# A graph network on one core: the edge sort shared with GpSimd, and attention with a kept second operand

## Chip, cores and metric

One core of a Trainium2 chip runs the whole program. The metric is the device time of one execution in microseconds (us). Engines are TensorE (PE; PEld is its loading of weights), VectorE (DVE), ScalarE (ACT), GpSimd (POOL) and SyncE (SP), which here only issues transfers. DVEq, PEq and the like are the sequencers of the engines.

## What is computed

Four layers on a graph of 1024 nodes with 512 features and 17408 edges, each with a residual and a layer norm behind it:

```
x = _layernorm(x + _L0_gnn_ref(x, edge_weight, ...))   # GCN: h = A_norm @ h; h @ W_gcn + b; leaky_relu(h @ W_mlp + b), twice
x = _layernorm(x + _L1_gnn_ref(x, edge_index, ...))    # GAT, 8 heads:
#   Wx = x @ Ws[h] + Wb[h];  s = Wx[v_tgt] @ a_w[h, :d] + Wx[v_src] @ a_w[h, d:] + a_b[h]
#   s = leaky_relu(s, 0.2);  alpha = softmax of s over the edges of a target;  out = sum of alpha * Wx[v_src]
x = _layernorm(x + _L2_gnn_ref(x, edge_attr_4, edge_attr_32, ...))   # gated messages per edge
x = _layernorm(x + _L3_gnn_ref(x, ...))                # x @ wc + mean over edges of (x @ wn)[dst] + bias
```

## The kernel before

The stages run one after the other, each as a block that all engines enter and leave together; between some blocks SyncE clears the semaphores of the last one (`clear_semaphores`). No planner orders anything: each engine runs its own list, in the order written, with waits on semaphores.

**The sort (`order_edges`).** The GCN and the GAT work on dense 1024x1024 matrices, kept in `c.pair` as 64 blocks of 128x128 (weights and counts side by side), and 3 more slots. To build them, the 17408 edges (136 tiles of 128, `TE`) are sorted by their pair of blocks into 200 tiles (`T2`). VectorE counts the edges of each of the 64 keys, then finds the place of every edge in two halves (`digits(n)`, three long operations over 64 keys x 68 tiles, L294, L296, L297, and five small ones). A place is split into a tile (`high`) and a row (`low`). For groups of four tiles (`hot(g)`) VectorE writes one-hot matrices `hot_low` (L310) and `hot_high` (L314, times a code that holds both ends of the edge), ScalarE multiplies a copy by `ratio`, so that it holds the weight (L237), and TensorE adds `hot_low^T @ hot_high` into one PSUM tile `perm_ps` (L367): a sort by matrix product. Three groups fit in the ring (`HR`). Beside this TensorE multiplies the two weights of each GCN layer into one (L344, L350), `keys_ps` gives the key of each sorted tile, SyncE fills the records in HBM with empty ones (L207) and clears `c.pair` (L212), which served as scratch until then.

**The building (`build_adjacency`).** 200 sorted tiles in 50 windows of four. VectorE writes `hot_j` and three of eight `hot_i` of a group, GpSimd the other five (L431), ScalarE weighs them (L445), TensorE multiplies (L530), VectorE adds the window to `c.pair` at the first key of the window (L495). TensorE also multiplies the wide bias `b_wide` by `w_mlp` (L508), VectorE adds it at the end (L501).

**The GCN (`gcn`).** Unchanged. GpSimd scatters the first 96 tiles of records to their places in HBM here (L637).

**The attention (`gat`).** Its second block works on 64 tiles, eight heads for each of eight blocks of 128 targets, all 1024 sources in the free dimension. For tile n, ScalarE writes the slope, 0.2 s + 0.2 t (`slope`, L1018), VectorE takes the larger of it and s + t (L1083) and then mask, logarithm of the edge count and maximum (L1087), ScalarE the exponential (L1025), TensorE eight transposes (`turn`, L1052), ScalarE the copy out of PSUM for six heads (L1032) and VectorE for two (L1095), TensorE the weighted sums (`add_up`, L1063). Once per block VectorE divides (`take_heads`, L1103 to L1105), adds to `c.x` (L1109) and measures for the norm (L548). `z` has four buffers, the transposed probabilities two.

## Time and profile before

| | |
|---|---|
| median of 3 runs | 1506.24 us (1505.31 to 1507.08) |
| the profiled execution, its own time | 1509.6 us |
| its span, first to last instruction | 1507.8 us |
| mean granted clock of TensorE | 0.941 |
| the sort, to its last copy | 4.1 to 172.9 us |
| the building, to its last addition | 175.2 to 299.4 us |
| GCN | 300.8 to 495.9 us |
| attention, edge part | 552.7 to 775.3 us |
| interaction and last layer | from 778.1 us |

Times of rows are counted from the span's start. The durations below are of that one execution. Busy time is not the same as being the limit: in a stage where two engines feed each other, what counts is which of them the other waits for.

### The profile page before, as it was taken

The numbers are of one execution on the slowest core, as the hardware profiler recorded it, in microseconds if no ns is written. First come the engines' busy times: TensorE is split into PE (matmuls) and PEld (weight loads), VectorE is DVE, ScalarE is ACT, GpSimd is POOL, SyncE is SP. The second block draws the span as 40 slices with busy tenths as digits, with TensorE's granted clock in tenths as the row PEclk, the third lists the DMA queues.
The fourth block names the chain that finished last, engine by engine and source line by source line (L and its number), as shares of the span: only waits on it lengthen the run. The fifth ranks groups of instructions, "written<-read, shape, count | busy, mean of one in ns | idle before, by whom it ended". The sixth has DMA issues, their size and how long they took to land. (4 is left out here: it accounts for less than half of the span.)

```text
span 1507.8 us, 22349 instructions
## 1 busy us (share of the span) xinstructions
PE 1367.3 (91%) x6738; PEld 804.4 (53%) x6738; DVE 1111.6 (74%) x1995; ACT 781.6 (52%) x2004; POOL 708.4 (47%) x752
## 2 busy tenths in 40 slices
PE   5779899899999789999967799999999999985998
PEld 2345477744444549999865344444444444433443
DVE  8976489864405379999841699999999999985033
ACT  1245345400000249988734588878888788851100
POOL 0000299717771027100005788888888888830000
PEclk9889999989999789989779899999999999997999
DMA  8993000020000200500013544444444444401001
GB/s 236 61 158 113 1 2 1 1 52 15 15 16 4 112 5 16 83 1 1 1 38 105 186 154 147 143 156 140 151 148 141 158 140 150 146 7 64 1 14 42
DMA packets 100038, 117.82 MB, mean 78 GB/s; under 512 B 50122, under 2 KB 82314, under 8 KB 99922
## 3 DMA queue, kind: packets, MB, share of 16 engines
q1 hardware_dynamic: 83569, 44.83, 16.0%
q0 software_dynamic: 16352, 71.55, 14.7%
q8 instruction: 59, 0.97, 0.3%
q14 instruction: 58, 0.47, 0.1%
HBM read 96.02 MB, written 11.55 MB: 71 GB/s over the span
## 5 line engine op out<-in xcount | busy, mean ns | idle before, releaser
L637 POOL DMA_INDIRECT records<-recs,place_i x136 | 143.5, 1055 | 134.2 <-POOLq L891 55.2
L431 POOL TENSOR_SCALAR hot_i<-iota_row,il 128x128 f32<-128x128 bf16 x125 | 108.1, 882 | 179.9 <-DVE il L453 171.8
L1483 POOL DMA_INDIRECT far<-far_rows,far_node x150 | 167.2, 1115 | 45.7 <-issue 26.2
L1063 PE MATMUL sum_ps<-wx,early_weights 128*128 128x65 f32 x1024 | 137.9, 294 | 13.5 <-DVE early_weights L1095 13.5
L1063 PEld LDWEIGHTS sum_ps<-wx,early_weights 128*128 128x128 f32 x1024 | 135.6, 214 | 15.4 <-DVE early_weights L1095 15.3
L1631 ACT ACTIVATE far<-far,recs 128x128 f32<-128x128 f32 x450 | 138.6, 386 | 0.0
L759 PE MATMUL gcn_ps<-pair,hs 128*128 128x512 f32 x256 | 113.0, 605 | 3.2 <-DVE hs L834 3.2
L367 PE MATMUL perm_ps<-hot_high,hot_low 128*128 128x400 f32 x272 | 95.4, 514 | 18.6 <-ACT hot_high L237 18.6
L1528 PE MATMUL near_ps<-near_parts,hot_t 128*128 x450 | 89.1, 336 | 14.0 <-DVE hot_t L1658 13.9
L1620 ACT ACTIVATE pair<-f_ps,recs 128x256 f32<-128x256 f32 x150 | 72.1, 480 | 51.9 <-PE s_ps L1564 51.9
L530 PE MATMUL built_ps<-hot_i,hot_j 128*128 128x256 f32 x400 | 94.4, 379 | 0.0
L1688 DVE TENSOR_TENSOR pair<-pair,s_ps 128x1024 f32<-128x1024 f32 x75 | 90.6, 1208 | 0.0
L445 ACT ACTIVATE hot_i<-hot_i,w_sorted 128x128 f32<-128x128 f32 x200 | 61.1, 388 | 56.0 <-DVE hot_i L476 56.0
L1564 PE MATMUL f_ps<-w,soft 32*128 32x512 f32 x300 | 85.5, 646 | 3.3 <-DVE soft L1680 3.3
L1564 PE MATMUL s_ps<-w,soft 32*128 32x512 f32 x300 | 85.5, 646 | 0.0
L367 PEld LDWEIGHTS perm_ps<-hot_high,hot_low 128*128 128x128 f32 x272 | 53.1, 196 | 60.5 <-DVE hot_low L310 19.8
L759 PEld LDWEIGHTS gcn_ps<-pair,hs 128*128 128x128 f32 x256 | 49.7, 195 | 65.6 <-issue 61.3
L530 PEld LDWEIGHTS built_ps<-hot_i,hot_j 128*128 128x128 f32 x400 | 75.9, 190 | 15.0
L1052 PE MATMUL turn_ps<-ident,prob 128*128 128x128 f32 x512 | 77.4, 301 | 7.0 <-ACT prob L1025 6.8
L1083 DVE SCALAR_TENSOR_TENSOR z<-s_all,t_j,z 128x1024 f32<-128x1024 f32 x64 | 82.1, 1283 | 1.7 <-ACT z L1018 1.7
L842 DVE SCALAR_TENSOR_TENSOR h<-gcn_out_ps,root_p,bias_gcn 128x512 f32<-128x512 f32 x16 | 12.0, 751 | 96.5 <-PE gcn_out_ps L769 96.5
L237 ACT ACTIVATE hot_high<-hot_high,ratio 128x200 f32<-128x200 f32 x136 | 51.7, 451 | 56.7 <-DVE hot_high L314 56.7
(333 smaller groups left out, 3186.1 us busy)
## 6 DMA issues: line engine op xcount, KB each, us to landing
pair<-zeros SPq DMA_DIRECT2D x1, 8576.0 KB, 49.8
places<-local_rows SPq DMA_DIRECT2D x75, 64.0 KB, 3.8
s_all<-s_rows SPq DMA_DIRECT2D x8, 512.0 KB, 8.0
records<-empty_record SPq DMA_DIRECT2D x1, 2925.0 KB, 61.3
far<-far_rows,far_node POOLq DMA_INDIRECT x150, 4.5
recs<-in_edge_attr SPq DMA_DIRECT2D x1, 2176.0 KB, 26.5
records<-recs,place_i POOLq DMA_INDIRECT x136, 2.2
w_gcn<-in_L_gnn_W_gcn SPq DMA_DIRECT2D x2, 1024.0 KB, 8.0
```

The costliest lines, as they stand in the source:

```text
L367: last = nc.tensor.matmul(perm_ps[:], hot_low[:, g % HR, k, :], hot_high[:, g % HR, k, :, :], start=False, stop=False)
L431: nc.gpsimd.tensor_scalar(hot_i[:, g % 2, k, 1, :], c.iota_row[:], il[:, t + k:t + k + 1], None, ALU.is_equal).then_inc(hot_i_ready, 1)
L530: nc.tensor.matmul(out, hot_j[:, g % 2, k, :], hot_i[:, g % 2, k, :, :], start=False, stop=False)
L637: c.nc.gpsimd.indirect_dma_start(c.rows[:, :], bass.IndirectOffsetOnAxis(ap=c.place_i[:, t:t + 1], axis=0), c.recs[:, t, :], None).then_in ...
L759: last = nc.tensor.matmul(ps[u % 4][:], hs[:, b, f * P:f * P + P], adjacency(c, b, half * FB, FB), start=(b == 0), stop=(b == NB - 1))
L1063: last = nc.tensor.matmul(sum_ps[b % 2][:, h // 4, at:at + DH + 1], prob_t[:, n % PS, k, :], wx[:, k, h, :], start=(k == 0), stop=(k == NB ...
L1083: nc.vector.scalar_tensor_tensor(z[:, n % ZS, :], s_all[:, h, :], t_j[:, h, b:b + 1], z[:, n % ZS, :], ALU.add, ALU.max).then_inc(leaked, 1)
L1483: nc.gpsimd.indirect_dma_start(far[:, u % UNROLL, k, :], None, c.far[:, :], bass.IndirectOffsetOnAxis(ap=far_node[:, t:t + 1], axis=0)) \
L1528: last = nc.tensor.matmul(near_ps[:, k, 0:3 * MUL], hot_t[:, u % 3, k * P:k * P + P], c.near[:, bass.ds(block_of, 1), n, P1_AT:X_AT], star ...
L1564: last = nc.tensor.matmul(to, soft[rows, :], c.w_2[rows, :], start=True, stop=True)
L1631: last = nc.scalar.activation(far[:, r, k, m * MUL:(m + 1) * MUL], far[:, r, k, (4 + m) * MUL:(5 + m) * MUL], ACT.Copy, scale=c.recs[:, u ...
L1688: nc.vector.tensor_tensor(weight[:, b, :, :, :], weight[:, b, :, :, :], s_ps[:].rearrange("p k (a v) -> p k a v", a=4), ALU.mult).then_inc ...
```

## The change

Three places, with the computation kept.

**The sort.** Places are found in four parts of 36, 32, 36 and 32 tiles. Of them 24, 20, 24 and 20 (22 groups, 88 tiles) still go through TensorE. The other 48 tiles GpSimd scatters as pairs (code, weight), 8 bytes per edge, to their places in an array `sorted_pairs` in HBM, which was cleared at the start; SyncE reads it back as `pairs_in`, and VectorE adds it to what TensorE sorted. `c.pair` is cleared in four pieces, since more of it serves as scratch. The bias product and the operations that turn the keys into `first_key` and `slots` come from the building into the sort. The records are filled with empty ones in the building.

**The attention.** t is constant within a softmax, so 0.2 t can be left out on both sides: the larger of s + 0.8 t and 0.2 s. The second operand is then the same for every block of targets. For the even heads it is kept (`s_low`, four heads), for the odd ones ScalarE writes it into `z` each time. The exponential works in place, the copies out of PSUM are all ScalarE's, the addition to `c.x` is GpSimd's, and VectorE measures the block three tiles later. GpSimd's remaining 40 scatters are spread over four blocks of targets.

```diff
+    sorted_pairs = nc.dram_tensor("sorted_pairs", [P * T2, 2], F32, kind="Internal").ap()
...
+        QUARTERS = (0, 36, 68, 104, TE)
+        BY_PE = (6, 5, 6, 5)
+        groups = [QUARTERS[n] // DG + g for n in range(4) for g in range(BY_PE[n])]
+        ready = [sum(BY_PE[0:n]) for n in range(5)]
+        sent = [range(QUARTERS[n] + BY_PE[n] * DG, QUARTERS[n + 1]) for n in range(4)]
+        SENT = sum(len(tiles) for tiles in sent)
+        flat = c.pair[:].rearrange("p k n i -> p (k n i)")
...
+                sp.wait_ge(zero_made, 1)
+                sp.dma_start(sorted_pairs.rearrange("(p t) n -> p (t n)", p=P), zeros[:]).then_inc(pairs_cleared, 16)
...
-                sp.wait_ge(dummy_made, 2)
-                sp.dma_start(c.rows.rearrange("(t p) r -> p t r", p=P), dummy[:].unsqueeze(1).to_broadcast([P, T, REC])) \
-                    .then_inc(filled, 16)
-                sp.wait_ge(zero_made, 1)
-                sp.wait_ge(placed, 2)
-                sp.wait_ge(w_out, LAYERS * FB)
-                sp.dma_start(c.pair[:].rearrange("p k n i -> p k (n i)"),
-                             zeros[:].unsqueeze(1).to_broadcast([P, KEYS + WIN - 1, 2 * P])).then_inc(cleared, 16)
+                sp.wait_ge(bias_made, LAYERS)
+                sp.wait_ge(tiles_counted, 1)
+                for k0, k1 in ((UPTO_END, PLACE_AT), (PLACE_END, KEYS + WIN - 1), (PLACE_AT, PLACE_END), (0, UPTO_END)):
+                    if k0 == PLACE_AT:
+                        sp.wait_ge(spots_made, 4)
+                    sp.dma_start(flat[:, k0 * 2 * P:k1 * 2 * P].rearrange("p (k n) -> p k n", n=2 * P),
+                                 zeros[:, 0:2 * P].unsqueeze(1).to_broadcast([P, k1 - k0, 2 * P])).then_inc(cleared, 16)
+                sp.wait_ge(pairs_sent, 16 * SENT)
+                sp.dma_start(pairs_in[:].rearrange("p t n -> p (t n)"), sorted_pairs.rearrange("(p t) n -> p (t n)", p=P)) \
+                    .then_inc(pairs_back, 16)
...
+                nc.scalar.copy(pairs[:, :, 1], weight[:]).then_inc(pairs_made, 1)
...
+                    if u == FB - 1:
+                        act.wait_ge(ratio_ready, 1)
+                        nc.scalar.copy(pairs[:, :, 0], code[:]).then_inc(pairs_made, 1)
+                act.wait_ge(c.gcn_in, c.gcn_inputs_in)
+                for l in range(LAYERS):
+                    nc.scalar.copy(b_wide[:, l, :, :], c.b_gcn[:, l, :].unsqueeze(2).to_broadcast([P, FB, P])) \
+                        .then_inc(wide, 1)
+                for n, g in enumerate(groups):
...
+                pool.wait_ge(pairs_made, 2)
+                for n in range(4):
+                    pool.wait_ge(spots_made, n + 1)
+                    for t in sent[n]:
+                        nc.gpsimd.indirect_dma_start(sorted_pairs[:, :],
+                                                     bass.IndirectOffsetOnAxis(ap=spot[:, t:t + 1], axis=0),
+                                                     pairs[:, t, :], None).then_inc(pairs_sent, 16)
...
+                    nc.vector.scalar_tensor_tensor(spot[:, at], low[:, at], float(T2), high[:, at], ALU.mult, ALU.add) \
+                        .then_inc(spots_made, 1)
+
+                def hot(n):
+                    t = groups[n] * DG
+                    if n >= HR:
+                        dve.wait_ge(hot_used, n - HR + 1)
...
                 digits(0)
-                for g in range(2):
-                    hot(g)
...
                 digits(1)
-                for g in range(2, 6):
-                    hot(g)
+                for n in range(HR, ready[1] + 1):
+                    hot(n)
+                digits(2)
+                for n in range(ready[1] + 1, ready[2] + 1):
+                    hot(n)
+                digits(3)
...
+                for n in range(ready[2] + 1, len(groups) - 2):
+                    hot(n)
                 dve.wait_ge(keys_ready, 1)
-                chain(nc.vector.tensor_scalar(c.key_of_tile[:], keys_ps[:], float(KEYS - 1), None, ALU.min))
+                keyed, _, _ = chained(dve, key_step)
+                keyed(nc.vector.tensor_scalar(c.key_of_tile[:], keys_ps[:], float(KEYS - 1), None, ALU.min))
+                keys = c.key_of_tile[:].rearrange("p (w r) -> p w r", r=WIN)
+                keyed(nc.vector.tensor_copy(c.first_key[:], keys[:, :, 0]))
+                keyed(nc.vector.tensor_tensor(ahead[:], keys, keys[:, :, 0:1].to_broadcast([P, T2 // WIN, WIN]),
+                                              ALU.subtract))
+                keyed(nc.vector.tensor_copy(slots_f[:], ahead[:, :, WIN - 1]))
+                for r in range(WIN - 2, -1, -1):
+                    keyed(nc.vector.scalar_tensor_tensor(slots_f[:], slots_f[:], float(WIN), ahead[:, :, r], ALU.mult,
+                                                         ALU.add))
+                keyed(nc.vector.tensor_copy(c.slots[:], slots_f[:]))
...
+                for n in range(len(groups) - 2, len(groups)):
+                    hot(n)
+                for l in range(LAYERS):
+                    dve.wait_ge(bias_made, l + 1)
+                    nc.vector.tensor_tensor(c.bias[:, l, :], w_ps[l][:], c.b_mlp[:, l, :], ALU.add).then_inc(bias_out, 1)
+                dve.wait_ge(bias_out, LAYERS)
+                dve.wait_ge(pairs_back, 16)
                 dve.wait_ge(perm_ready, 1)
-                chain(nc.vector.tensor_copy(c.code_i[:], perm_ps[:, 0:T2]))
-                chain(nc.vector.tensor_copy(c.w_sorted[:], perm_ps[:, T2:2 * T2]))
+                chain(nc.vector.tensor_tensor(c.code[:], perm_ps[:, 0:T2], pairs_in[:, :, 0], ALU.add))
+                chain(nc.vector.tensor_tensor(c.w_sorted[:], perm_ps[:, T2:2 * T2], pairs_in[:, :, 1], ALU.add))
+                chain(nc.vector.tensor_copy(c.code_i[:], c.code[:]))
...
+                pe.wait_ge(wide, LAYERS)
+                pe.wait_ge(w_out, LAYERS * FB)
+                for l in range(LAYERS):
+                    for k in range(FB):
+                        last = nc.tensor.matmul(w_ps[l][:], b_wide[:, l, k, :], c.w_mlp[:, l, k, :],
+                                                start=(k == 0), stop=(k == FB - 1))
+                    last.then_inc(bias_made, 1)
...
+                for n in range(len(groups)):
...
+            @block.sync
+            def _(sp):
+                sp.dma_start(c.rows.rearrange("(t p) r -> p t r", p=P),
+                             c.dummy[:].unsqueeze(1).to_broadcast([P, T, REC])).then_inc(filled, 16)
+                sp.wait_ge(filled, 16)
...
-    ZS, ES, PS = 4, 3, 2
-    ON_DVE = (2, 6)
+    ZS, PS, LEAD = 4, 2, 3
+    RECORDS_TURN = (TE - SCATTERED + 3) // 4
...
+                nc.vector.tensor_scalar(t_high[:], t_j[:], 0.8, None, ALU.mult).then_inc(t_ready, 1)
...
+            s_low = sb("s_low", [P, HEADS // 2, N])
...
-                scatter_records(c, SCATTERED, TE)
+                for b in range(NB):
+                    scatter_records(c, min(TE, SCATTERED + b * RECORDS_TURN), min(TE, SCATTERED + (b + 1) * RECORDS_TURN))
+                    pool.wait_ge(heads_out, b + 1)
+                    nc.gpsimd.tensor_tensor(c.x[:, b, :], c.x[:, b, :], head[:, b % 2, :], ALU.add) \
+                        .then_inc(heads_added, 1)
...
-                    if n >= ZS:
-                        act.wait_ge(probs_ready, n - ZS + 1)
-                    nc.scalar.activation(z[:, n % ZS, :], s_all[:, h, :], ACT.Identity, bias=t_low[:, h, b:b + 1],
-                                         scale=0.2).then_inc(sloped, 1)
+                    if h % 2:
+                        if n >= ZS:
+                            act.wait_ge(probs_turned, n - ZS + 1)
+                        nc.scalar.mul(z[:, n % ZS, :], s_all[:, h, :], 0.2).then_inc(sloped, 1)
+                    elif b == 0:
+                        nc.scalar.mul(s_low[:, h // 2, :], s_all[:, h, :], 0.2).then_inc(low_made, 1)
 
                 def exponential(n):
                     act.wait_ge(topped, n + 1)
-                    if n >= ES:
-                        act.wait_ge(probs_turned, n - ES + 1)
-                    nc.scalar.activation(prob[:, n % ES, :], z[:, n % ZS, :], ACT.Exp, bias=top[:, n:n + 1],
-                                         scale=-1.0).then_inc(probs_ready, 1)
+                    zed = z[:, n % ZS, :]
+                    nc.scalar.activation(zed, zed, ACT.Exp, bias=top[:, n:n + 1], scale=-1.0).then_inc(probs_ready, 1)
 
                 def take_turned(n):
                     act.wait_ge(probs_turned, n + 1)
                     if n >= PS:
                         act.wait_ge(sums_ready, n - PS + 1)
-                    nc.scalar.copy(prob_t[:, n % PS, :, :], turn_ps[n % 2][:]).then_inc(turned_by[n % HEADS in ON_DVE], 1)
-
-                slope(0)
-                slope(1)
...
+                for n in range(LEAD):
+                    slope(n)
                 for n in range(TILES):
-                    if n + 2 < TILES:
-                        slope(n + 2)
                     exponential(n)
-                    if n and (n - 1) % HEADS not in ON_DVE:
+                    if n:
                         take_turned(n - 1)
+                    if n + LEAD < TILES:
+                        slope(n + LEAD)
...
+                    if h % 2:
+                        dve.wait_ge(sloped, n // 2 + 1)
+                        low = z[:, n % ZS, :]
+                    else:
+                        dve.wait_ge(low_made, min(n, HEADS - 2) // 2 + 1)
+                        if n >= ZS:
+                            dve.wait_ge(probs_turned, n - ZS + 1)
+                        low = s_low[:, h // 2, :]
+                    nc.vector.scalar_tensor_tensor(z[:, n % ZS, :], s_all[:, h, :], t_high[:, h, b:b + 1], low,
+                                                   ALU.add, ALU.max).then_inc(leaked, 1)
...
-                def take_turned(n):
-                    dve.wait_ge(probs_turned, n + 1)
-                    if n >= PS:
-                        dve.wait_ge(sums_ready, n - PS + 1)
-                    nc.vector.tensor_copy(prob_t[:, n % PS, :, :], turn_ps[n % 2][:]) \
-                        .then_inc(turned_by[n % HEADS in ON_DVE], 1)
...
+                def weigh_block(b):
+                    dve.wait_ge(heads_added, b + 1)
                     measure(b, c.x[:, b, :])
 
                 highest(0)
+                highest(1)
                 for n in range(TILES):
-                    if n + 1 < TILES:
-                        highest(n + 1)
-                    if n and (n - 1) % HEADS in ON_DVE:
-                        take_turned(n - 1)
-                    if n >= HEADS + 2 and n % HEADS == 2:
+                    if n + 2 < TILES:
+                        highest(n + 2)
+                    if n >= HEADS and n % HEADS == 2:
                         take_heads(n // HEADS - 1)
+                    if n >= HEADS and n % HEADS == 5:
+                        weigh_block(n // HEADS - 1)
                 take_heads(NB - 1)
+                weigh_block(NB - 1)
```

How it stands on the engines. First VectorE in the sort, from the first part's places on; before (`pair` is the scratch, L294 to L304 are `digits`, L310 and L314 are `hot`):

```order
L304 CAST low<-part 128x68
L310 TENSOR_TENSOR hot_low<-iota_row,low 128x512
L314 TENSOR_SCALAR hot_high<-iota_tile,high,code 128x200 x4
L310 TENSOR_TENSOR hot_low<-iota_row,low 128x512
L314 TENSOR_SCALAR hot_high<-iota_tile,high,code 128x200 x4
L294 TENSOR_TENSOR pair<-pair,shift 128x64x68
L296 TENSOR_TENSOR pair<-pair,in_key 128x64x68
L297 TENSOR_REDUCE place<-pair 128x68
```

and now, where L331 to L342 are `digits` and L349, L353 are `hot`:

```order
L341 CAST low<-pair 128x36
L342 SCALAR_TENSOR_TENSOR spot<-low,high 128x36
L349 TENSOR_TENSOR hot_low<-iota_row,low 128x512
L353 TENSOR_SCALAR hot_high<-iota_tile,high,code 128x200 x4
L349 TENSOR_TENSOR hot_low<-iota_row,low 128x512
L353 TENSOR_SCALAR hot_high<-iota_tile,high,code 128x200 x4
L349 TENSOR_TENSOR hot_low<-iota_row,low 128x512
L353 TENSOR_SCALAR hot_high<-iota_tile,high,code 128x200 x4
L331 TENSOR_TENSOR pair<-pair,shift 128x64x32
L333 TENSOR_TENSOR pair<-pair,in_key 128x64x32
L334 TENSOR_REDUCE pair<-pair 128x32
```

A part has fewer tiles and ends in `spot`, and three groups instead of two stand ahead of the next part's long operations.

TensorE between the sort and the building, before (`perm_ps` is the sort, `bias_ps` the bias product, `built_ps` a window):

```order
L367 MATMUL perm_ps<-hot_high,hot_low 128x400 x28
L372 MATMUL keys_ps<-past,ones 128x200
L367 MATMUL perm_ps<-hot_high,hot_low 128x400 x108
L374 MATMUL perm_ps<-zeros 128x400
L194 UNCONDITIONAL_BRANCH
L503 UNCONDITIONAL_BRANCH
L508 MATMUL bias_ps<-early_weights,b_wide 128x512 x8
L513 TENSOR_LOAD slots
```

and now (L426 is the bias product):

```order
L411 MATMUL w_ps<-early_weights,pair 128x512 x16
L426 MATMUL w_ps<-early_weights,pair 128x512 x8
L431 MATMUL perm_ps<-zeros 128x400
L436 MATMUL perm_ps<-hot_high,hot_low 128x400 x52
L441 MATMUL keys_ps<-past,ones 128x200
L436 MATMUL perm_ps<-hot_high,hot_low 128x400 x36
L443 MATMUL perm_ps<-zeros 128x400
L210 UNCONDITIONAL_BRANCH
L556 UNCONDITIONAL_BRANCH
L560 TENSOR_LOAD slots
```

The bias product has moved ahead of the sort, which is 88 products long, and `slots` is read first in the building.

ScalarE in the attention, before, three tiles (L1018 slope, L1025 exponential, L1032 copy of the transposed tile):

```order
L1018 ACTIVATE z<-s_all,t_low 128x1024
L1025 ACTIVATE prob<-z,top 128x1024
L1032 COPY early_weights<-turn_ps 128x1024
L1018 ACTIVATE z<-s_all,t_low 128x1024
L1025 ACTIVATE prob<-z,top 128x1024
L1032 COPY early_weights<-turn_ps 128x1024
L1018 ACTIVATE z<-s_all,t_low 128x1024
L1025 ACTIVATE prob<-z,top 128x1024
L1018 ACTIVATE z<-s_all,t_low 128x1024
```

and now, from the second block on (L1069 slope of an odd head, L1076 exponential, L1082 copy):

```order
L1069 ACTIVATE z<-s_all 128x1024
L1076 ACTIVATE z<-z,early_weights 128x1024
L1082 COPY early_weights<-turn_ps 128x1024
L1076 ACTIVATE z<-z,early_weights 128x1024
L1082 COPY early_weights<-turn_ps 128x1024
L1069 ACTIVATE z<-s_all 128x1024
L1076 ACTIVATE z<-z,early_weights 128x1024
L1082 COPY early_weights<-turn_ps 128x1024
```

A slope stands only before every second exponential, and a copy behind each.

## Rows read from the trace of the kernel before

**Rows 1.** The page: busy us of an engine, share of the span, instructions.
```profile
PE 1367.3 (91%) x6738; PEld 804.4 (53%) x6738; DVE 1111.6 (74%) x1995; ACT 781.6 (52%) x2004; POOL 708.4 (47%) x752
```
**Rows 2.** Timeline of the sort: start, us, engine, line, operation, count, idle before.
```profile
40.98 4.69 DVE L294 TENSOR_TENSOR pair<-pair,shift 128x4352 f32<-128x4352 f32 x1
...
72.63 7.92 DVE L297 TENSOR_REDUCE place<-pair 128x68 f32<-128x4352 f32 x1
...
81.74 0.69 DVE L310 TENSOR_TENSOR hot_low<-iota_row,low 128x512 f32<-128x512 bf16 x1
...
83.37 15.24 PE L367 MATMUL perm_ps<-hot_high,hot_low 128*128 128x400 f32 x40 [14.74 <-ACT hot_high L237]
...
99.07 72.81 PE L367 MATMUL perm_ps<-hot_high,hot_low 128*128 128x400 f32 x216
```
**Rows 3.** Timeline of the GCN, GpSimd's scatters and a VectorE operation beside one.
```profile
338.97 2.29 DVE L723 TENSOR_TENSOR h<-early_weights 128x2048 f32<-128x2048 f32 x1
339.04 3.07 POOL L637 DMA_INDIRECT records<-recs,place_i  x1 [0.30 <-issue]
...
349.64 0.97 POOL L637 DMA_INDIRECT records<-recs,place_i  x1 [0.30 <-issue]
```
**Rows 4.** The page, transfers: count, KB each, us from issue to landing.
```profile
pair<-zeros SPq DMA_DIRECT2D x1, 8576.0 KB, 49.8
...
records<-empty_record SPq DMA_DIRECT2D x1, 2925.0 KB, 61.3
...
records<-recs,place_i POOLq DMA_INDIRECT x136, 2.2
```
**Rows 5.** Timeline of the building, its head and its end.
```profile
176.36 9.97 PE L508 MATMUL bias_ps<-early_weights,b_wide 128*128 128x512 f32 x16 [4.32 <-ACT b_wide L437]
...
180.79 4.79 ACT L445 ACTIVATE hot_i<-hot_i,w_sorted 128x128 f32<-128x128 f32 x16 [4.48 <-DVE hot_i L476]
...
186.17 0.60 PE L519 MATMUL built_ps<-zero_build 128*128 128x512 bf16 x2
...
296.54 0.19 PE L532 MATMUL built_ps<-zero_build 128*128 128x2 bf16 x2
...
298.02 1.41 DVE L501 TENSOR_TENSOR bias_gcn<-bias_ps,b_mlp 128x512 f32<-128x512 f32 x2
```
**Rows 6.** The page, groups: count, busy us, mean ns of one, idle before.
```profile
L431 POOL TENSOR_SCALAR hot_i<-iota_row,il 128x128 f32<-128x128 bf16 x125 | 108.1, 882 | 179.9 <-DVE il L453 171.8
```
**Rows 7.** Attention blocks: stretch, us, busy PE, PEld, DVE, ACT, POOL, clock, DMA, GB/s.
```profile
587.24:611.80 24.56, 22.64 (x190) 22.23 (x190) 24.15 (x32) 22.76 (x23) 17.48 (x15) 0.93 0.06 14
...
636.34:664.15 27.81, 26.10 (x194) 25.87 (x194) 24.16 (x34) 22.87 (x23) 0.00 (x0) 0.82 0.00 1
664.15:688.62 24.47, 22.47 (x203) 22.00 (x203) 24.06 (x34) 23.11 (x24) 0.00 (x0) 1.00 0.01 1
```
**Rows 8.** Timeline of the attention's edge part.
```profile
569.28 1.04 PE L1052 MATMUL turn_ps<-ident,prob 128*128 128x128 f32 x8
...
571.89 1.04 PE L1052 MATMUL turn_ps<-ident,prob 128*128 128x128 f32 x8
...
624.54 1.14 ACT L1025 ACTIVATE prob<-z,top 128x1024 f32<-128x1024 f32 x1
...
625.58 1.00 ACT L1032 COPY early_weights<-turn_ps 128x1024 f32<-128x1024 f32 x1
...
626.48 1.16 ACT L1018 ACTIVATE z<-s_all,t_low 128x1024 f32<-128x1024 f32 x1
...
642.57 3.39 PE L1063 MATMUL sum_ps<-wx,early_weights 128*128 128x65 f32 x16 [1.71 <-DVE early_weights L1095]
...
767.62 0.17 DVE L1103 TENSOR_SCALAR den<-sum_ps 128x8 f32<-128x8 f32 x1 [4.91 <-PE sum_ps L1063]
```
**Rows 9.** Groups of VectorE in the attention: count, busy us, mean ns, idle before.
```profile
L1095 DVE COPY early_weights<-turn_ps 128x1024 f32<-128x1024 f32 x16 | 19.5, 1220 | 14.2 <-PE turn_ps L1052 14.2
...
L1109 DVE TENSOR_TENSOR x_sb<-x_sb,early_weights 128x512 f32<-128x512 f32 x8 | 5.5, 691 | 0.3
```

160 lines of the change are left out of this document (66 added, 94 removed).

## The prediction

> **What bounds the kernel now.** I read the page first. TensorE is busy for 91% of the span and VectorE for 74% [rows 1], but the kernel is a row of stages, and each is read by itself. Three stages are touched: the sort, the building of the matrices, and the edge part of the attention.
>
> *The sort.* The timeline of VectorE and TensorE shows two limits in turn. Half of the places costs VectorE 4.69 us for each of two long operations and 7.92 us for the reduction, and some 1.2 us of small operations lie between the reduction's end at 80.55 and the next hot matrices at 81.74 [rows 2]. The first half begins at 40.98. TensorE works off the two groups it had and is then idle for 14.74 us. From 83.37 on it is TensorE alone that sets the pace: 216 records are 108 of the 128x400 products, in 72.81 us, so 0.674 us each and 2.7 us for a group of four [rows 2]. The last product is in at 171.9.
>
> *The building.* TensorE first spends 9.97 us on the sixteen records of the bias product, and the first window's product comes only at 186.17; the last window is added at 298.0, after which VectorE adds the biases, 1.41 us [rows 5]. GpSimd, with five of eight hot matrices per group at 0.882 us each [rows 6], 4.41 us,, is nearly as close to the limit as TensorE, since 50 windows take it (296.7 - 186.2)/50 = 2.21 us each, which is 4.42 us per group.
>
> *The attention.* One block of 128 targets is eight tiles. In the stretch 664.15 to 688.62 the block takes 24.47 us, in which VectorE is busy 24.06, TensorE 22.47 and ScalarE 23.11, at a granted clock of 1.00: VectorE sets the pace. TensorE's own pace is the distance of two tiles, 571.89 - 569.28 = 2.61 us, or 20.9 us per block. In the stretch 636.34 to 664.15 it is 27.81 us at a clock of 0.82, with the same work: TensorE waited 1.71 us for a copy on VectorE, and its next sixteen records took 3.39 us where 1.90 is usual, which is the lower of its two clocks (1.2 instead of 2.4 GHz) [rows 7, 8].
>
> **The sort, after.** The table of starts, worked out. A tile costs VectorE (4.69 + 4.69 + 7.92)/68 = 0.254 us of places; the small operations, now with one more (`spot`), I put at 1.4 us a part. So a part of 36 tiles is 10.6 us and one of 32 is 9.5 us. A group of hot matrices costs it 1.8 us (estimate: 0.69 us for the first operation, the rest by four smaller ones), and the first product follows 83.37 - 81.74 = 1.6 us behind a group's start [rows 2].
> Part 1 ends at 41.0 + 10.6 = 51.6, three groups at 57.0, part 2 at 66.5. TensorE is not ready for them: ScalarE now waits for `ratio` within the weights and copies `code`, 1.1 us, so the second weights end at 58.4 and not at 57.3; the wide biases (1.1 us) follow at 60.3, and the bias product, moved here, is eight products of 512 columns, 8 x 0.674 x 512/400 = 6.9 us at the full clock, 9.97 us as it ran before [rows 5]. I take 7: TensorE begins at 67.3. The ring of three lets VectorE make group 6 when group 3 is used (78.1), so part 3 runs from 79.9 to 90.5. TensorE is out of work at 86.3 and gets the next product at 92.1: 5.8 us idle. In the same way part 4 runs from 99.5 to 109.0, the three operations of `past` (0.8 us) lie behind it, and TensorE is idle from 105.5 to 111.5. Then ten groups are 27.0 us, the keys and the closing product 0.9: 139.4. Behind the 14.74 us of idleness before, twenty products took 15.24 us where 20 x 0.674 is 13.5, so each of two idle spells may cost up to 1.7 us of lower clock; I add 1.6 in all. **The last product is in at 141.0 instead of 171.9: -30.9 us**, +0.4 for the third operation behind it and +0.5 (estimate) for eight more semaphores cleared at the border. **-30.0.** If the bias product runs as before and both spells cost 1.7, it is -25.
>
> What has to be hidden under this: *the 48 scattered tiles.* A scatter of 128 records takes GpSimd 1.27 us where VectorE leaves it alone (0.97 busy and 0.30 of issue), and 3.37 us beside VectorE's 2048-element operation of two inputs [rows 3]. The first can begin at 52; 48 in a row are 61 us. The two long operations of each of parts 2, 3 and 4, 4.4 to 5 us a part, stand in their way, some 14 us. So GpSimd is never more than a part behind, begins the last twelve soon after 109.0 and ends them by about 128; landing, 2.2 us for the scatters of before [rows 4], and the reading back, some 3, make 133, against 141. The margin is gone at 1.75 us per scatter throughout, (141 - 5.2 - 52)/48. *The clearing of the matrices*, now in four pieces: all 67 slots landed in 49.8 us behind a queue still full of empty records [rows 4]. The last 34 can start at 109.0, and half of 49.8 is 25: 134, with the reading back behind them on SyncE's queue 137. *The filling with empty records* goes to the building, which is over 100 us long and has no other transfer; it landed in 61.3 us [rows 4]: nothing. The keys' operations (2.5 us) stand between groups 19 and 20 on VectorE, with three groups made ahead: nothing.
>
> A rule of the skill speaks against the scattering. The row first: in the attention block 587.24 to 611.80 GpSimd issues 15 scatters, and the block takes 24.56 us with VectorE busy 24.15; the block without any takes 24.47 with 24.06 [rows 7]. VectorE loses nothing to them, and I charge nothing. The Trainium skill, "SBUF — State Buffer", section "Who interferes with whom", says that a VectorE instruction in a two-port mode, or with two inputs in SBUF against a GpSimd instruction that reads there, competes with GpSimd for one port pair, and that whoever comes second stands fully still; by that rule VectorE too could lose the time of a scatter, and the sum would be that of the rival on the ports below.
>
> **The building, after.** The bias product is gone from its head, and so are VectorE's nine operations on the keys, 2.0 us. ScalarE's first weighted matrix, at 180.79 before, comes 2.0 earlier, at 3.6 us from the border's end (175.2); GpSimd's five of group 0 end at 5.4, so that the second window is done at 7.5 us and the remaining 48 take 106.1: 113.6, against 121.5 before. TensorE now warms up here and not in the bias product, which costs up to 9.97 - 6.9 = 3.1 us. I take half: -7.9 + 1.6 = -6.3, and -1.4 for the two bias additions at the end, which now lie in the sort's slack [rows 5]. **-7.7**, between -6 and -9.3.
>
> **The attention, after.** VectorE loses two copies of 1.22 us per block and one addition of 0.69 [rows 9]: 24.47 - 2.44 - 0.69 = 21.3 us. ScalarE's exponent takes 1.04 from start to start, its copy 0.90, and a slope at most 1.16 [rows 8]; with four slopes fewer and two copies more its block is 8 x 1.04 + 8 x 0.90 + 4 x 1.16 = 20.2. TensorE stays at 20.9. So two engines stand within 0.4 us of each other, and what one loses it cannot catch up. Floors: TensorE, from its fourth tile at 569.28 (the start is the same, thirteen tiles on VectorE now against twelve and two copies), 60 x 2.61 and two last sums, 4.4: 730.3. VectorE: first block closed at 587.2, six more of 21.3, three tiles and its share of the closing, some 5 for the way through the others: about 730 too. I add 4 us for their waiting on each other: 734, and 0.6 because GpSimd adds the block to x at the end, slower than VectorE. Before, it ended at 767.6 [rows 8]. **-33, of which I take -32.** GpSimd's additions (eight, under 1.5 us each) and its ten scatters per block (12.7 us of 21.3) fit; the records are back long before the block's end.
>
> **Sum.** -30.0 - 7.7 - 32 = -69.7. Against the profiled execution's own 1509.6 us that is 1439.9; that execution lies 3.4 us above the median of the runs, 1506.2, so the forecast is **1436.5, say 1437 us**.
>
> **Rivals.**
> *The clock in the attention.* The floors hold only while TensorE runs at its full clock. For it: the block from 636.34 is 3.3 us longer than the next [rows 7], one of two such among eight, although TensorE had 3.6 us of slack per block. Against it: the spell at 642.57 began behind a wait for a VectorE copy that is taken out [rows 8]. With no slack, a spell of 12 us at half the clock (642.57 to 654.5) costs 6: three are +18 us. **1455.** Chance 0.25.
> *The scatters are late.* At 2.0 us each they end at 148, VectorE waits for the pairs until 153, and the sort gives 12 us less: **1449**. For it: beside operations of 0.7 us and more GpSimd's scatters lengthen. Against: few operations in the sort are over 1 us. Chance 0.10.
> *Slower.* At 3.37 us each, the row beside VectorE's long operation [rows 3], 48 of them from 52 on end at 213.8 and the sort at 219, 47 us later than before; with -39.7 from the rest, **1513**. It decides from 3.2 us per scatter on. Against it: that row has a 2.29 us operation beside every scatter, the sort has such only in its parts. Chance 0.02.
> *The ports hold VectorE.* If each of the 24 scatters beside parts 3 and 4 stopped it for its 0.97 us, 23 us go and the sort gives 7: **1460**. The blocks of [rows 7] speak against it. Chance 0.08.
> *It goes better*: the idle spells cost no clock, the building starts warm and the attention reaches its floors, 37: **1429**. Chance 0.10.
> The forecast itself: 0.45.
>
> **Range and chances.** 1421 to 1461: below it the floors of all three with nothing lost, above it the second rival of the attention with a weak sort. Within 0.2% (3 us, what a measurement of this kernel can tell from no change) I leave 0.01; slower 0.03; faster 0.96.
>
> **What would show it.** In the profile after: 88 products of the sort in two idle spells of some 6 us around 86 to 92 and 105 to 112, and the last at about 141; the scatters ending by 128 and VectorE not waiting for the pairs; the first window of the building some 4 us behind its start and not 11; attention blocks of 21 to 22 us with a granted clock above 0.95 and TensorE busy over 95%. It is wrong if VectorE waits for `pairs_in` at the end of the sort, if the products there run at the lower clock for long, or if attention blocks stay near 24 us.

## The result and the profile after

The changed kernel takes 1439.89 us in the median of 4 runs (1439.18 to 1441.75), the kernel before 1505.78 us (4 runs, 1504.55 to 1507.08). The ratio is 0.9561, with a 95% interval of 0.9549 to 0.9573. 1437 us was forecast. The profiled execution took 1439.7 us, where the sum of the steps had given 1439.9. The forecast of the median lay 3.4 us below that sum, because the profiled execution of the kernel before was 3.4 us longer than its median; the changed kernel's profiled execution is no longer than its median. So the gain is 65.9 us by the medians and 69.9 us by the two profiled executions, and which stages hold the 4 us between them isn't shown.

The page's row of the engines, against [rows 1]: every engine but GpSimd has less to do.

```profile
PE 1310.6 (91%) x6642; PEld 762.9 (53%) x6642; DVE 1075.6 (75%) x1932; ACT 746.3 (52%) x1946; POOL 780.3 (54%) x808
```

*The sort.* Timeline of TensorE and VectorE, against [rows 2]:

```profile
58.01 7.13 PE L426 MATMUL w_ps<-early_weights,pair 128*128 128x512 f32 x16 [1.71 <-ACT pair L257]
...
65.15 18.97 PE L436 MATMUL perm_ps<-hot_high,hot_low 128*128 128x400 f32 x56
90.48 15.97 PE L436 MATMUL perm_ps<-hot_high,hot_low 128*128 128x400 f32 x40 [6.36 <-ACT hot_high L263]
112.55 4.44 PE L436 MATMUL perm_ps<-hot_high,hot_low 128*128 128x400 f32 x8 [6.09 <-ACT hot_high L263]
...
117.44 24.45 PE L436 MATMUL perm_ps<-hot_high,hot_low 128*128 128x400 f32 x72
141.73 0.33 PE L443 MATMUL perm_ps<-zeros 128*128 128x400 bf16 x1
142.20 0.37 DVE L393 TENSOR_TENSOR code_sorted<-perm_ps,pairs_in 128x200 f32<-128x200 f32 x1 [4.73 <-PE perm_ps L443]
```

176 records are the 88 products, broken by two idle spells of 6.4 and 6.1 us. Behind each spell the granted clock was 0.50 for some microseconds: 20 products took 15.97 us and 4 took 4.44, where the pace of [rows 2] gives 13.5 and 2.7. VectorE's last wait names TensorE, not the pairs. Next GpSimd's scatters: one beside VectorE's 2048-element operation of two inputs (3.09 us), one left alone, the last one, and the group of all 48; [rows 3] has the like of before:

```profile
56.97 3.09 POOL L277 DMA_INDIRECT sorted_pairs<-pairs,spot  x1 [0.30 <-issue]
...
63.97 0.97 POOL L277 DMA_INDIRECT sorted_pairs<-pairs,spot  x1 [0.30 <-issue]
...
125.40 0.97 POOL L277 DMA_INDIRECT sorted_pairs<-pairs,spot  x1 [0.30 <-issue]
L277 POOL DMA_INDIRECT sorted_pairs<-pairs,spot x48 | 58.9, 1227 | 63.1 <-DVE spot L342 49.1
```

*The building and what follows.* Its head and its end, against [rows 5], and the first products of the graph convolution (GCN):

```profile
147.31 1.03 PE L566 MATMUL built_ps<-zero_build 128*128 128x512 bf16 x2 [5.25 <-DVE zero_build L517]
149.43 1.57 ACT L511 ACTIVATE hot_i<-hot_i,w_sorted 128x128 f32<-128x128 f32 x5 [12.47 <-DVE hot_i L532]
149.97 3.53 PE L577 MATMUL built_ps<-hot_i,hot_j 128*128 128x256 f32 x8 [1.63 <-ACT hot_i L511]
...
261.89 1.22 DVE L551 TENSOR_TENSOR pair<-pair,built_ps 128x1024 f32 x1 [0.99 <-PE built_ps L579]
...
264.28 13.97 PE L790 MATMUL deg_b<-pair,ones 128*128 128x512 f32 x32 [2.54 <-PEq L64]
```

The first window's products take 3.53 us where 1.89 is usual: the granted clock was 0.55 in that stretch, right behind the idle border (the point where all engines leave one block and enter the next). In the kernel before the same `deg_b` group begins at 300.79 and takes 15.67 us.

*The attention.* Blocks by stretch (us, busy PE, PEld, DVE, ACT, POOL, clock, DMA, GB/s), against [rows 7]:

```profile
548.37:570.71 22.34, 22.34 (x208) 22.34 (x206) 22.00 (x29) 21.33 (x23) 13.07 (x11) 1.00 0.04 10
...
593.03:615.36 22.33, 21.64 (x194) 21.25 (x193) 21.98 (x29) 19.89 (x21) 13.04 (x11) 1.00 0.06 14
...
637.68:660.00 22.32, 21.62 (x194) 21.22 (x193) 21.97 (x29) 19.87 (x21) 2.26 (x1) 1.00 0.01 1
```

The six full blocks behind the first are alike to 0.02 us at a clock of 1.00 (the first begins at 0.51, here as before); the last denominators are taken at 698.06 (767.62 before, [rows 8]). The stretch where VectorE loses its time, in order of start, and the groups of the same two operations:

```profile
594.08 1.28 DVE L1139 SCALAR_TENSOR_TENSOR z<-s_all,t_high,z 128x1024 f32<-128x1024 f32 x1
...
594.25 2.24 POOL L1051 TENSOR_TENSOR x_sb<-x_sb,early_weights 128x512 f32<-128x512 f32 x1 [6.38 <-DVE early_weights L1154]
...
595.39 2.18 DVE L1143 CUSTOM_DVE_ANT_0 z<-pair,z 128x1024 f32<-128x1024 f32 x1
...
597.61 1.15 ACT L1076 ACTIVATE z<-z,early_weights 128x1024 f32<-128x1024 f32 x1 [1.44 <-DVE early_weights L1143]
```

```profile
L1143 DVE CUSTOM_DVE_ANT_0 z<-pair,z 128x1024 f32<-128x1024 f32 x64 | 85.2, 1331 | 2.2
...
L1051 POOL TENSOR_TENSOR x_sb<-x_sb,early_weights 128x512 f32<-128x512 f32 x8 | 17.0, 2125 | 115.5 <-DVE early_weights L1154 115.5
```

```profile
699.26 1.26 POOL L1051 TENSOR_TENSOR x_sb<-x_sb,early_weights 128x512 f32<-128x512 f32 x1 [13.48 <-DVE early_weights L1154]
```

GpSimd's addition begins at 594.25, while VectorE's L1139 runs its usual 1.28 us. The next operation of VectorE, which overlaps the addition's second half, takes 2.18 us where 1.23 is usual. ScalarE then waits 1.44 us for it. The group says the same of the whole edge part: (1331 - 1227) x 64 = 6.7 us, which is seven operations stretched by 0.95. The eighth addition, at 699.26, has no VectorE operation beside it and takes 1.26 us, while the other seven take 2.25: each side holds the other for about 1 us.

**The ledger of the two profiled executions**, stage by stage (us):

| stage | forecast | measured | read from |
|---|---|---|---|
| sort, to the border's end | -30.0 | -29.1 | 175.2 and 146.1 |
| building and its border | -7.7 | -7.4 | 125.6 and 118.2 to the first `deg_b` product |
| GCN and the attention's set-up | 0 | -2.7 | 253.1 and 250.4, to the edge part's first VectorE operation at 553.88 and 514.66 |
| edge part of the attention | -32 | -30.3 | 213.7 and 183.4, to the last denominators |
| rest | 0 | -0.4 | the remainder to -69.9 |

### The profile page after: what moved, and what is told of

It reads as the page before. It is cut to its first block and busy times, and to the rows that moved or that the text cites. A ratio compares the mean times of both kernels' runs of the same rounds, so it can differ in the third digit from the quotient of the medians.

```text
span 1437.9 us, 22060 instructions
## 1 busy us (share of the span) xinstructions
PE 1310.6 (91%) x6642; PEld 762.9 (53%) x6642; DVE 1075.6 (75%) x1932; ACT 746.3 (52%) x1946; POOL 780.3 (54%) x808
## 5 line engine op out<-in xcount | busy, mean ns | idle before, releaser
L688 POOL DMA_INDIRECT records<-recs,place_i x136 | 139.5, 1025 | 130.5 <-POOLq L936 55.2
L1112 PE MATMUL sum_ps<-wx,early_weights 128*128 128x65 f32 x1024 | 124.4, 276 | 0.0
L1112 PEld LDWEIGHTS sum_ps<-wx,early_weights 128*128 128x128 f32 x1024 | 121.4, 195 | 0.6
L277 POOL DMA_INDIRECT sorted_pairs<-pairs,spot x48 | 58.9, 1227 | 63.1 <-DVE spot L342 49.1
L1143 DVE CUSTOM_DVE_ANT_0 z<-pair,z 128x1024 f32<-128x1024 f32 x64 | 85.2, 1331 | 2.2
L1076 ACT ACTIVATE z<-z,early_weights 128x1024 f32<-128x1024 f32 x64 | 73.4, 1147 | 13.6 <-DVE early_weights L1143 13.6
L1051 POOL TENSOR_TENSOR x_sb<-x_sb,early_weights 128x512 f32<-128x512 f32 x8 | 17.0, 2125 | 115.5 <-DVE early_weights L1154 115.5
L1102 PE MATMUL turn_ps<-ident,z 128*128 128x128 f32 x512 | 70.2, 282 | 10.0 <-ACT z L1076 10.0
## 6 DMA issues: line engine op xcount, KB each, us to landing
records<-empty_record SPq DMA_DIRECT2D x1, 2925.0 KB, 61.5
```

The lines of the kernel that those rows point to most:

```text
L688: c.nc.gpsimd.indirect_dma_start(c.rows[:, :], bass.IndirectOffsetOnAxis(ap=c.place_i[:, t:t + 1], axis=0), c.recs[:, t, :], None).then_in ...
L1076: nc.scalar.activation(zed, zed, ACT.Exp, bias=top[:, n:n + 1], scale=-1.0).then_inc(probs_ready, 1)
L1112: last = nc.tensor.matmul(sum_ps[b % 2][:, h // 4, at:at + DH + 1], prob_t[:, n % PS, k, :], wx[:, k, h, :], start=(k == 0), stop=(k == NB ...
L1143: nc.vector.tensor_tensor_reduce(out=zed, in0=log_num(b), in1=zed, scale=-1.0, scalar=0.1 * BIG, op0=ALU.add, op1=ALU.min, accum_out=top[: ...
```

## The experiments

All timed kernels ran beside the kernel before on their own chip. The first column of numbers in a profile row is the start in us.

**One half at a time.** First the attention's function alone put into the kernel before, then the changed kernel with the attention's function of before.

> The kernel before with only the function of the attention (gat) taken from the change; sort and building as before. Theory: the two parts are independent, and the attention gives 30.3 us wherever it starts (its edge part ran 213.7 us to its last denominators before, 183.4 after): 1505.8 - 30.3 = 1475.5 us, between 1474 and 1477. Blocks of 22.3 us with a granted clock of 1.00. Rival: the clean clock of the attention (1.00 in every block) came from what ran ahead of it in the changed kernel; then one or two blocks run at half the clock again, as 636 to 664 did before, and the time is 1479 to 1483 us.

Measured: 1477.58 us (5 runs, 1476.8 to 1478.6), ratio 0.9805 (0.979 to 0.982) to a before of 1506.92: -29.3 us. That is 0.6 us above the range, with a before 1.1 us above the one that the range was counted from. Its edge part took 183.4 us, as expected, and its blocks are those of the changed kernel:

```profile
586.88:609.20 22.32, 22.32 (x208) 22.32 (x206) 22.00 (x28) 21.30 (x22) 13.08 (x11) 1.00 0.04 11
```

All six took 22.3 us at a granted clock of 1.00. The rival falls: the even blocks come from the attention's own code.

> The change with the attention function of before. Theory: sort, border and building give 36.5 us at the start of the graph convolution, and some 2.7 us more behind it, of which 1.7 are the first products of the graph convolution (13.97 us where they took 15.67 before, as the idle spell ahead of them is 2.5 us and no longer 4.1): 1505.8 - 36.5 - 2.7 = 1466.6, or 1470.1 by taking the attention's 30.3 off the change's gain of 65.9; so 1466 to 1471 us. Rival: the 2.7 us come from the attention's own set-up (its first operations changed too): then 1469.3 or more here, and they show in the kernel with the attention alone instead, at 1472.8.

Measured: 1467.04 us (1465.6 to 1470.7), ratio 0.9734 (0.9718 to 0.9751): -39.9 us, as the theory had it. In its attention the blocks of 24.5 us are back, with two of 27.8 among them, as in the kernel before ([rows 7] show one). From the first `deg_b` product to the edge part it took 250.45 us, as the changed kernel did (250.38), so the 2.7 us there are not from the attention's code. The two halves sum to 0.0461, the whole change gave 0.0439; the intervals (0.0012 to 0.0017 either way) don't part them.

**What the addition on GpSimd costs.** Four edits of the same line.

```diff
-                    nc.gpsimd.tensor_tensor(c.x[:, b, :], c.x[:, b, :], head[:, b % 2, :], ALU.add)
+                    nc.vector.tensor_tensor(c.x[:, b, :], c.x[:, b, :], head[:, b % 2, :], ALU.add)
```

> The change with one edit: the eight additions of a block's heads to x run on VectorE (0.69 us each before) and not on GpSimd (2.1 us each). Theory: GpSimd's addition holds VectorE back for 0.95 us in each block (one operation of two inputs takes 2.18 us beside it where 1.23 is usual), so VectorE gets 0.95 back and pays 0.69: a block of 22.32 becomes 22.06, seven blocks give 1.8 us, and the end, where VectorE waits for the last addition, 0.7 us: 1437.4 us, between 1436.5 and 1438.5. Rival: the stretched operation has another cause, VectorE only gets 0.69 us of work more per block: 22.9 to 23.0, and 1444 to 1445 us. Second rival: VectorE does not set the block and nothing moves, 1439.9.

Measured: 1436.87 us (1436.3 to 1437.3), ratio 0.9533 (0.9518 to 0.9547). Stretches of one block, and the group of L1140, which is L1143 of the changed kernel:

```profile
593.55:615.63 22.08, 21.78 (x197) 21.43 (x197) 21.70 (x30) 19.88 (x21) 0.00 (x0) 1.00 0.01 1
```

```profile
L1140 DVE CUSTOM_DVE_ANT_0 z<-pair,z 128x1024 f32<-128x1024 f32 x64 | 78.4, 1226 | 2.2
```

No stretched operation is left, the block is 22.08 where 22.06 was expected: VectorE does one operation more and is done sooner. The interval of the ratio lies wholly below that of the change (0.9549 to 0.9573).

> The change with the eight additions left out (x keeps its old value, so the layer norm behind it works on other numbers). Theory: VectorE gets 0.95 us back in each block, 22.32 becomes 21.4, which is where my forecast of the block stood (21.3), and the end 2.1 us: 1439.9 - 7 x 0.95 - 2 = 1431 us, between 1430 and 1433. The bound under it is TensorE's 20.9 per block. Rival: VectorE is not what sets the block beyond 22.0, and only the end gets shorter: 1436 to 1438 us.

This kernel leaves the additions out, and with them a part of the result. Measured: 1429.99 us (4 runs, 1429.4 to 1430.5), at the lower edge of its range. The block:

```profile
591.75:613.11 21.36, 21.36 (x198) 21.36 (x198) 21.02 (x28) 20.32 (x22) 0.00 (x0) 1.00 0.01 2
```

That is 0.96 us less than 22.32, and close to the 21.3 on which the forecast rested. The edge part took 176.7 us, 6.7 less than in the changed kernel.

```diff
+                    nc.gpsimd.tensor_tensor(spare, c.x[:, b, :], head[:, b % 2, :], ALU.add)
                     nc.gpsimd.tensor_tensor(c.x[:, b, :], c.x[:, b, :], head[:, b % 2, :], ALU.add)
```

> The change with one more addition of the same kind on GpSimd in each block (x + heads into a spare tile, read by nobody), ahead of the real one. Theory: each addition that reads two operands from SBUF holds up the operation of VectorE beside it that does the same, by 0.95 us; VectorE is the engine that sets the block, so a block goes from 22.32 to 23.3 us, eight times, and the last wait grows by 2.1: 1439.9 + 7.6 + 2 = 1449 us, between 1446 and 1451; two of the eight operations over the mask per block take 2.2 us and not one. Rival: the slowing of one VectorE operation is absorbed in the wait of the engines for each other; blocks stay within 0.3 us of 22.32, and only the end is 2 us later: 1442 us.

Measured: 1446.46 us (4 runs, 1445.8 to 1448.0). One stretch of a block's head:

```profile
596.90 2.26 POOL L1054 TENSOR_TENSOR early_weights<-x_sb,early_weights 128x512 f32<-128x512 f32 x1 [5.16 <-DVE early_weights L1158]
599.10 2.26 POOL L1055 TENSOR_TENSOR x_sb<-x_sb,early_weights 128x512 f32<-128x512 f32 x1
```

```profile
596.73 1.27 DVE L1143 SCALAR_TENSOR_TENSOR z<-s_all,t_high,z 128x1024 f32<-128x1024 f32 x1
598.04 2.20 DVE L1147 CUSTOM_DVE_ANT_0 z<-pair,z 128x1024 f32<-128x1024 f32 x1
...
600.17 2.28 DVE L1143 SCALAR_TENSOR_TENSOR z<-s_all,t_high,s_low 128x1024 f32<-128x1024 f32 x1
602.48 1.23 DVE L1147 CUSTOM_DVE_ANT_0 z<-pair,z 128x1024 f32<-128x1024 f32 x1
```

The second addition holds the next VectorE operation, of another kind but also with two operands in SBUF, for another 1.0 us; the block is 23.37 us, as expected. The time is at the lower edge of the range: the edge part is 7.0 us longer, and the 2 us more at the end did not come.

> The same, but the additional operation on GpSimd has one operand (heads x 1.0 into the spare tile). Theory: what matters is that GpSimd reads SBUF through the pair of ports, so a GpSimd operation of one operand holds VectorE as well, by its own duration or less: 0.5 to 0.95 us per block, 1444 to 1449 us. Rival: only two operands on both engines get into each other's way; blocks stay at 22.32 and the time is 1440 to 1442 us.

Measured: 1442.94 us (4 runs, 1442.0 to 1444.0). The same head of a block:

```profile
594.19 2.45 POOL L1054 TENSOR_SCALAR early_weights<-early_weights 128x512 f32<-128x512 f32 x1 [5.17 <-DVE early_weights L1158]
```

```profile
595.32 1.51 DVE L1147 CUSTOM_DVE_ANT_0 z<-pair,z 128x1024 f32<-128x1024 f32 x1
...
596.77 2.28 DVE L1143 SCALAR_TENSOR_TENSOR z<-s_all,t_high,s_low 128x1024 f32<-128x1024 f32 x1
```

The operation of one operand (L1054) takes 2.45 us beside two of VectorE, and lengthens the second of these only from 1.23 to 1.51; the real addition behind it lengthens the next to 2.28. The block is 22.7 us, 0.3 to 0.4 more. So both expectations miss: a GpSimd operation of one operand costs VectorE a third of a microsecond, not nothing and not a whole one.

These five kernels (21.36, 22.08, 22.32, 22.7 and 23.37 us per block) show that VectorE sets the block and that each two-operand GpSimd operation beside it costs the block 0.96 to 1.05 us. The Trainium skill, "SBUF — State Buffer", section "Who interferes with whom", says that a VectorE instruction with two SBUF inputs and a GpSimd instruction that reads there exclude each other, the one issued second standing still. For the addition the rows agree: L1139 came first and lost nothing, the addition took 2.24 us and not 1.26, and L1143 behind it lost 0.95. For the operation of one operand they agree only in part: L1147 ran beside the last 1.3 us of it and lost 0.28, not the whole. The measurement decides there; why it is so little stays open.

**What the scatters are worth, and how far they go.** All 34 groups on TensorE, nothing scattered:

```diff
-        BY_PE = (6, 5, 6, 5)
+        BY_PE = (9, 8, 9, 8)
```

> The change with all 34 groups of tiles on TensorE and nothing scattered; places in four parts, the moved keys and bias product, the filling in the building and the attention stay as in the change. Theory: TensorE sets the sort's end; 12 groups more are 12 x 2.71 = 32.5 us, less the 4.73 us that the closing waits: no, that wait is of the last product and stays. So the last product comes at 141.7 + 32.5 = 174.2 where it was 171.9 in the kernel before: the four parts by themselves give nothing, since their two idle spells of 6 us and the bias product in front (7 us) take what the early start gives. 1439.9 + 32.5 = 1472.4 us, between 1470 and 1475. Rival: the scatters slow VectorE or TensorE while they run (small operations of 0.18 us become 0.31 beside them), so that without them the parts are shorter and the idle spells smaller: 1466 to 1469 us.

Measured: 1474.13 us (4 runs, 1472.2 to 1475.1), ratio 0.979 (0.9774 to 0.9806). TensorE in the sort:

```profile
63.65 27.03 PE L436 MATMUL perm_ps<-hot_high,hot_low 128*128 128x400 f32 x80
96.75 23.62 PE L436 MATMUL perm_ps<-hot_high,hot_low 128*128 128x400 f32 x64 [6.07 <-ACT hot_high L263]
126.17 5.46 PE L436 MATMUL perm_ps<-hot_high,hot_low 128*128 128x400 f32 x8 [5.80 <-ACT hot_high L263]
...
172.49 0.33 PE L443 MATMUL perm_ps<-zeros 128*128 128x400 bf16 x1
```

The last product comes at 172.5, where it was 171.9 before: the four parts and the bias product (7.1 us), which now stands ahead of them, together leave the end of the sort where it was, and its 30 us are the twelve groups that TensorE no longer does. The idle spells are 0.3 us shorter each than with scatters, so what the scatters take from VectorE is a few tenths.

```diff
-        BY_PE = (6, 5, 6, 5)
+        BY_PE = (6, 5, 5, 3)
...
```

> The change with 19 groups on TensorE and 60 tiles scattered instead of 22 and 48 (BY_PE = (6, 5, 5, 3)), and the third part of the places computed right behind the second. Theory: TensorE sets the end of the sort, 2.7 us for a group, and its idle spells stay about 12 us in sum; three groups fewer are 8.1 us: last product at 133.6 instead of 141.7, 1431.8 us in all. The scatters end at about 124 and are read back by 129, the clearing lands by 122. Rival: the scatters are then the last, at 1.6 us each with those beside VectorE's long operations at 3: sixty from 52 on end at 148 and the sort gives nothing more or loses: 1440 to 1450 us.

Measured: 1445.6 us (5 runs, 1440.3 to 1446.8), ratio 0.9586 (0.9567 to 0.9606): no gain, and in the median slower than the change, though the intervals still touch. TensorE was done at 132.5 (133.6 expected); then VectorE:

```profile
145.64 0.37 DVE L393 TENSOR_TENSOR code_sorted<-perm_ps,pairs_in 128x200 f32<-128x200 f32 x1 [17.34 <-DMA pairs_in<-sorted_pairs]
```

The rival was right: the scatters are the last, and the time lies in its 1440 to 1450 us, though they end at 142 and not at its 148. I had taken the group's mean of 1.23 us for the pace, but between two scatters lie 0.30 us of issue more: 48 take 74 us, some 1.53 each, and 60 end at 142.1. Three of the five runs took 5 us more than the other two, at a mean clock of 0.954 to 0.955 against 0.958 to 0.960.

The next four ran on one chip, the changed kernel among them.

> The changed kernel itself once more, on the chip on which the three kernels beside it run, so that they can be compared with it: 1439.9 us, between 1438.5 and 1442.

Measured: 1439.77 us (5 runs, 1435.8 to 1443.9), ratio 0.9556 (0.9534 to 0.9579).

> The change with 52 tiles scattered and 21 groups on TensorE (BY_PE = (6, 5, 6, 4)). Theory: a scatter takes 1.28 us from start to start and 1.53 on the mean with those held up by VectorE (48 from 52.4 to 126.4), so 52 end at about 132 and are read back by 136; TensorE's last product comes one group, 2.7 us, earlier than 141.7: 139.0, still behind the scatters. 1439.9 - 2.7 = 1437.2 us, between 1436 and 1438.5. Rival: the end of the sort already hangs on the scatters or on the clearing, and nothing is gained: 1440 us or more.

Measured: 1439.83 us (1434.9 to 1444.0). The last product of the profiled execution is at 138.63 against 140.83 in the changed kernel's of this chip, so the sort did give the 2.2 us. It was lost again in the GCN, first `deg_b` of this kernel and then of the changed one:

```profile
261.00 15.67 PE L790 MATMUL deg_b<-pair,ones 128*128 128x512 f32 x32 [2.55 <-PEq L64]
```

```profile
263.51 13.97 PE L790 MATMUL deg_b<-pair,ones 128*128 128x512 f32 x32 [2.54 <-PEq L64]
```

Same products, same idle time ahead, 1.7 us more; the group behind it took 58.16 us against 56.90. A gain of 2 us can't be told from such differences.

```diff
-        QUARTERS = (0, 36, 68, 104, TE)
-        BY_PE = (6, 5, 6, 5)
+        QUARTERS = (0, 28, 56, 84, 112, TE)
+        BY_PE = (5, 4, 4, 4, 4)
...
                 digits(1)
-                for n in range(HR, ready[1] + 1):
-                    hot(n)
                 digits(2)
```

> 52 tiles scattered, the places in five parts of 28, 28, 28, 28 and 24 tiles, the third part computed right behind the second, the fourth and fifth ahead of groups 9 and 15, and the eight additions of the attention on VectorE. Theory: TensorE's idle spells in the sort shrink from 12.4 to about 9 us in sum, which is 3 us beside the 2.7 of the group less; the sort then ends where the scatters do, at about 136; with 3 us from the addition: 1439.9 - 2.7 - 2.5 - 3 = 1431.7 us, between 1430 and 1434. Rival: with more parts each long operation of VectorE holds up more scatters; they end at 140 and the gain over the four parts is gone: 1434 to 1437 us.

Measured: 1434.93 us (1430.5 to 1437.6), ratio 0.9517 (0.9496 to 0.9539): 4.8 us below the changed kernel on the same chip, the lowest median of the complete kernels. It lies in the rival's range (1434 to 1437), not in the theory's (1430 to 1434), though the scatters ended at 132.3 and not at the rival's 140. Most of the gain is the additions' move to VectorE: in the profiled executions this kernel is 1.7 us ahead at the first `deg_b` product but only 0.5 us at the edge part; the edge part, with its last addition, gives 3.6 more. By itself that move gave 1436.87 us on another chip, with a ratio of 0.9533 (0.9518 to 0.9547), and the intervals don't part the two; what the five parts add isn't shown. TensorE's idle spells shrank to 2.5, 4.2 and 4.0 us, and now the scatters end the sort:

```profile
136.63 0.33 PE L444 MATMUL perm_ps<-zeros 128*128 128x400 bf16 x1
```

```profile
138.53 0.37 DVE L394 TENSOR_TENSOR code_sorted<-perm_ps,pairs_in 128x200 f32<-128x200 f32 x1 [6.63 <-DMA pairs_in<-sorted_pairs]
```

**The filling left in the sort.**

> The change with the empty records written where they were before, in the sort, on the same queue ahead of the clearing of the matrices, while the pairs are scattered. Theory: the move was not needed; filling (61.3 us of transfer before) and clearing (8.6 MB, some 25 us at the rate of the trace) fit between 40 us and 134 us, and the time stays at 1440 us within 1. Rival: the scatters and the last piece of the clearing, issued at 111.5, land behind what is left of the filling; VectorE waits for the pairs or the border for the matrices, 5 to 15 us: 1445 to 1455 us.

Measured: 1441.7 us (1438.9 to 1446.2), ratio 0.9575 (0.9556 to 0.9595). VectorE's wait at the end of the sort, and the filling's transfer (us to landing; 61.5 in the changed kernel):

```profile
146.91 0.37 DVE L398 TENSOR_TENSOR code_sorted<-perm_ps,pairs_in 128x200 f32<-128x200 f32 x1 [10.35 <-DMA pairs_in<-sorted_pairs]
```

```profile
records<-empty_record SPq DMA_DIRECT2D x1, 2925.0 KB, 78.6
```

The sort ends 5.6 us later than the changed kernel's on this chip (141.30), which is the wait that the rival named: the 200 KB of pairs land 15.5 us behind their issue where 2.4 are usual. So the sort is faster with the filling out of the way. The time of the whole kernel doesn't show it clearly: it lost only 1.9 us in the median, within both intervals and short of the rival's 1445. In the profiled execution the group of 56.90 us took 55.20, the attention's first block 1.5 us less at a higher granted clock, and everything behind the edge part 2.6 us less; whether this comes with the filling's place or with the execution stays open.

## Why the prediction was right, and which steps were not

- *Sort, last product 141.0.* 141.7, and partly by luck. Both idle spells were where they were put, within 2 us, and 0.1 to 0.6 us longer. TensorE began at 65.15 and not at 67.3, as the second weights ended at 56.3 and not at 58.4. That made up for the lower clock behind the spells, which cost 2.5 and 1.7 us where 1.6 had been added for both. The parts of VectorE ran as counted (part 3 from 78.1 to 89.0). Scatters: last one at 126.4 (forecast 128), no wait for the pairs. The kernel without scatters shows that the gain is the twelve groups, and that the four parts with the moved bias product give nothing more.
- *The rule on the ports, weighed in the prediction against the scatters.* Scatters cost VectorE next to nothing, as [rows 7] had it: blocks with ten of them took 22.33 us, blocks without 22.32. That rival (1460) is out.
- *Building -7.7.* -7.4. The second window's products were done 9.6 us behind the border, where 7.5 was forecast without the lower clock and 1.6 added for it; the lower clock at the head cost 1.6 in the products and 0.4 in the clearing ahead of them.
- *Attention -32: the step that failed.* It said of GpSimd's additions "eight, under 1.5 us each" that they "fit". Left alone an addition takes 1.26 us, so the length was right; what counts is that seven of them run beside VectorE and each stops it for 0.95. The block was 22.32 and not 21.3, and the edge part 6.7 us longer than without the additions. I had put 4 us for the engines' waiting on each other, and that hardly existed: the kernel that leaves the additions out has blocks of 21.36 and an edge part of 176.7 us, where the forecast's end at 730 without such waiting is 176.1. That miss, and the 1 us between -33 and the -32 taken, covered 5 of the 6.7 us by luck, and the stage came out 1.7 short.
- *The clock in the attention.* The rival at 0.25 didn't come: 1.00 in every full block behind the first, here and with the attention alone, while the code of before showed two blocks of 27.8 again. What was feared was that an engine without slack would fall to the lower clock; TensorE was busy for 21.6 of 22.3 us or more, and the clock did not fall.
- *GCN and set-up, 0.* -2.7, not forecast: 1.7 in the `deg_b` products (13.97 instead of 15.67), 1.0 in the group behind them (56.90 instead of 57.89). A part of it comes and goes with the execution: the kernel with the attention alone, which has the code of before up to there, took 15.48 and 56.90, 1.2 us less in the stage. I first took the shorter idle time ahead (2.5 us, 4.1 before) for the cause. Eleven of the twelve profiled kernels with the new building have 13.97 us there, but the twelfth, with 52 tiles scattered, had 2.55 us of idle time and 15.67 all the same. Why the clock differs there stays open.
- *The sum.* -69.9 in the profiled executions where -69.7 was forecast, closer than its terms: the unforeseen 2.7 us of the GCN made up for the 0.9, 0.3 and 1.7 us that sort, building and attention fell short. The median came out 3.4 us above the 1436.5 of the forecast, as the 3.4 us taken off for the profiled execution had no counterpart in the changed kernel.

## What to carry to other kernels

Before work goes to GpSimd because it has room, look at what VectorE runs beside it: if both read two operands from SBUF, moving a 0.69 us addition cost VectorE 0.95 us, and it was cheaper to keep it. A pace is the distance between starts, not the mean duration: 1.23 us of scatter were 1.53. When two engines share a job, count the end of both for one step further in either direction: here 48 and 52 of 136 tiles gave the same time, and with 60 the second engine was the last, 10 us behind the first.
